# Gram blocks dealt anew, row writes moved to another queue, and Wv transposed in an earlier pass

### Which function is being tuned?

```python
xn = _layernorm(x)
# graph convolution
support = xn @ W
out = segment_sum(support[src] * edge_w[:, None], dst, num_segments=2500)
# mixer: 16 heads of 64; the norms are taken over the WHOLE of q and k
q = xn @ Wq.T + bq;  k = xn @ Wk.T + bk;  v = xn @ Wv.T + bv
q = q / norm(q);     k = k / norm(k)
s = sum(phi(q) * phi(k), -1)          # phi(t) = exp(weights @ t) * exp(-sum(t*t)/2) / sqrt(64)
mix = s * v / s
x = x + out + mix
x = x + bitlinear_ffn(_layernorm(x))  # ternary weights, 8-bit activations, silu(gate) * up
```

### What does the change do?

1. The Gram blocks are dealt anew: left four banks, right seven, eleven in all; the columns D to D+2 are now the end of longer segments; block (4, 4) shares a matmul with block (4, 0) by symmetry (columns 0 to 128 and 512 to 640). The banks go in rotation (`% 8`), and each is released by itself (`bank_ready`, `bank_done`).
2. The row writes (`xnT`) are issued by ScalarE; the first six weight tiles are loaded at the fourteenth Gram item; the first matrix's zero strips are spaced by Gram items.
3. Wv is loaded, transposed and written to DRAM (`wvT`) in the second half of the map pass; read back, it is split tile by tile while the last tile of the pass with W is multiplied.
4. The first two sources of the aggregation have buffers of their own and are split before the last tile of `z`; the load of the next A goes ahead, and loads of tiles that nobody reads are gone.
5. A Sqrt is run early; bdqk is made in four parts.

```diff
-G_LEFT = [(0, 0, 512, 0, 0), (0, 512, 1024, 1, 0), (1, 128, 640, 2, 0), (1, 640, EXT, 3, 0), (0, D, EXT, 3, 386)]
-G_RIGHT = [(2, 256, 768, 0, 0), (2, 768, EXT, 1, 0), (7, 896, EXT, 1, 258), (4, D, EXT, 1, 388), (3, 384, 896, 2, 0),
-           (3, 896, EXT, 3, 0), (6, 768, EXT, 3, 130), (4, 512, 1024, 4, 0), (5, 640, EXT, 5, 0)]
+G_LEFT = [(0, 0, 512, 0, 0), (0, 640, EXT, 1, 0), (1, 128, 640, 2, 0), (1, 640, EXT, 3, 0)]
+G_RIGHT = [(2, 256, 768, 0, 0), (2, 768, EXT, 1, 0), (7, 896, EXT, 1, 258), (3, 384, 896, 2, 0), (3, 896, EXT, 3, 0),
+           (6, 768, EXT, 3, 130), (4, None, 256, 4, 0), (4, 640, EXT, 5, 0), (5, 640, EXT, 6, 0)]
...
+    def bank_ready(eng, pos):
+
+        if pos >= 8 + NB:
+            eng.wait_ge(s_bs, pos - 8 - NB + 1)
+        elif pos >= 8:
+            eng.wait_ge(s_gev, GEV[pos - 8])
...
-        sp.wait_ge(s_st, 6)
+        sp.wait_ge(s_kout, 32)
+        for b in range(2):
+            load_key_rows(sp, b, b)
+        sp.wait_ge(s_gm, 14)
         for n in range(6):
             load_raw(n, s_raw[0])
-
-        for t in range(TILES):
-            sp.wait_ge(s_xev[t % 2], t // 2 + 1)
-            sp.dma_start(xnT_d[t].rearrange("p k r -> p (k r)"), XT[:, t % GT].rearrange("p k r -> p (k r)")).then_inc(s_xTout[t % GT], 16)
...
+            j = t - V_TURN
+            if 0 <= j < KT:
+                sp.wait_ge(s_vev, j + 1)
+                sp.dma_start(wvT_d[:, :, j * P:(j + 1) * P].rearrange("k p n -> p k n"),
+                             by_block(stage[:, j % 2, :])).then_inc(s_vout, 16)
...
         wait_stage4(sp)
+        load_next_A(1)
...
         for r in range(STRIPS):
-            if r >= 4:
-                pool.wait_ge(s_gm, r - 3)
+            if r:
+                pool.wait_ge(s_gm, min(3 * r, TILES))
             zero_strip(0, r)
...
+        def write_transposed(n):
+            act.wait_ge(s_xev[n % 2], n // 2 + 1)
+            act.dma_start(xnT_d[n].rearrange("p k r -> p (k r)"), XT[:, n % GT].rearrange("p k r -> p (k r)")).then_inc(s_xTout[n % GT], 16)
...
+        for k in range(KT):
+            if k == KT - 1:
+                sources_out(HALF - 1, 1)
+            else:
+                act.wait_ge(s_wk, k + 1)
+            act.wait_ge(s_wv[int(1 < k < 7)], v_in[k])
+            nc.scalar.activation(WH[:, k, :], v_rows[k], ACT.Copy).then_inc(s_vh, 1)
...
         low_of_sources(0, 0, 0)
+        low_of_sources(1, 1, 0)
         stage4_tile(9, 1)
-        low_of_sources(1, 1, 0)
...
         pe.wait_ge(s_norm, 1)
-        nc.tensor.matmul(PS[:, 7, 0:2], earlier[:, 0, :], norms[:, 0, :], start=True, stop=True).then_inc(s_norm, 1)
+        nc.tensor.matmul(PS[:, 1, 0:2], earlier[:, 0, :], norms[:, 0, :], start=True, stop=True).then_inc(s_norm, 1)
...
+        for t in range(V_TURN, TILES):
+            map_tile(t // 2, t % 2)
+            j = t - V_TURN
+            if j < KT:
+                pe.wait_ge(s_stage[j % 2], 32 + 16 * (KT // 2) + 16 * (j // 2) + 16)
+                if j >= 2:
+                    pe.wait_ge(s_vev, j - 1)
+                transposes(2 + j % 2, stage[:, j % 2, :]).then_inc(s_vtr, 1)
...
         for i in range(2):
             pe.wait_ge(s_xtl[i], 2 * HALF + 1)
             pe.wait_ge(s_supev[i], HALF)
-            tile_products(i, WH, WL, half_ready=rows_of_half if i == 0 else None)
+            tile_products(i, WH, WL, ready=s_vl if i == 0 else None)
```

More of the change, by code:

```diff
@@ L201, in layer_kernel @@
     xt = e2("xt", [P, 2, KT, ROWS])
-    xtH = [e2(f"xtH{i}", [P, KT, ROWS], F32R) for i in range(2)]
-    xtL = [e2(f"xtL{i}", [P, KT, ROWS], F32R) for i in range(2)]
+    xtH, xtL = zip(*[[e2(f"xt{x}{i}", [P, KT, ROWS], F32R) for x in "HL"] for i in range(2)])
+    e2s = zone("E2s", cursor["E2x"], cursor["E2x"] + 4 * 4 * KT * ROWS)
+    SH0, SL0, SH1 = [e2s(f"{n}_first", [P, D], F32R) for n in ("SH0", "SL0", "SH1")]
     e2b = zone("E2b", E_AT, END_AT)
@@ L332, in layer_kernel @@
     s_zx = sems("s_zx", 2)
+    s_vtr = sem("s_vtr")
+    s_vev = sem("s_vev")
+    s_vout = sem("s_vout")
+    s_wk = sem("s_wk")
+    s_vh = sem("s_vh")
+    s_vl = sem("s_vl")
+    s_bank = sem("s_bank")
     s_hi = sem("s_hi")
@@ L508, in _ @@
                     load_v_rows(j)
-        sp.wait_ge(s_wtr[0], 1)
+        sp.wait_ge(s_vl, 2)
         load_v_rows(7)
-        sp.wait_ge(s_wtr[0], KT // 2)
+        sp.wait_ge(s_vl, KT - 1)
         sp.dma_start(bvb[:, :], bv.rearrange("(o n) -> o n", o=1).to_broadcast([P, D])).then_inc(s_wT, 16)
-        for i in range(2):
-            sp.wait_ge(s_wtr[i], KT // 2)
+        sp.wait_ge(s_vl, KT)
         def load_x(t, i):
@@ L549, in stage4_tile @@
             sp.wait_ge(s_xtl[i], h + 2 * HALF + 1)
-            load_tile(nxt, i)
+            if not isinstance(h, int) or t + 2 < TILES:
+                load_tile(nxt, i)
+            elif i:
+                load_next_A(0)
             if chunk is None and isinstance(h, int) and t < 6:
@@ L562, in stage4_tile @@
             split_rows(sp, z_d[bass.ds(t * ROWS, ROWS), :], zx[:, i, :], s_xout[i])
[L563 to L566, removed]
+            if t + 2 < TILES:
+                sp.wait_ge(s_xout[i], h * 32 + 32)
+                load_x(nxt, i)
         for h in range(3):
@@ L698, in transposed_rows, with evacuate_gram @@
             nc.scalar.activation(XT[:, n % GT], by_block(two_banks(2 + n % 2))[:, :, 0:ROWS], ACT.Copy).then_inc(s_xev[n % 2], 1)
[L700 to L703, removed]
+        def write_transposed(n):
+            act.wait_ge(s_xev[n % 2], n // 2 + 1)
+            act.dma_start(xnT_d[n].rearrange("p k r -> p (k r)"), XT[:, n % GT].rearrange("p k r -> p (k r)")).then_inc(s_xTout[n % GT], 16)
+        def evacuate_gram(right, b):
+            bank_done(act, right, b)
+            for lo, hi, scale in (RIGHT_SCALES if right else LEFT_SCALES)[b]:
+                pos = b + right * NL
+                nc.scalar.activation(Gs[:, pos, lo:hi], PS[:, pos % 8, lo:hi], ACT.Copy, scale=scale).then_inc(s_gev, 1)
         act.wait_ge(s_const, 4)
@@ L727, in _ @@
                                      ACT.Copy).then_inc(s_ev0, 1)
+        write_transposed(TILES - 1)
         high_of_rows(TILES + 1)
-        act.wait_ge(s_gm, TILES)
         act.wait_ge(s_kout, 32)
-        evacuate_gram(LEFT_BANKS, LEFT_SCALES, 0, range(4))
+        for b in range(NL):
+            evacuate_gram(0, b)
         for n in range(TILES + 2, G_ITEMS):
@@ L750, in _ @@
             high_of_weights(0, j)
[L751 to L756, removed]
+        for b in range(NR):
+            evacuate_gram(1, b)
+            if b in (2, 4):
+                high_of_weights(0, 1 + b // 2)
         nc.scalar.activation(raw[:, KT:2 * KT, D:EXT], bias[:, 1], ACT.Copy).then_inc(s_ev0, 1)
@@ L788, in _, with sources_out @@
                 nc.scalar.activation(WH[:, t, :], stage[:, t % 2, :], ACT.Copy).then_inc(s_w2h, 1)
+            j = t - V_TURN
+            if 0 <= j < KT:
+                act.wait_ge(s_vtr, j + 1)
+                nc.scalar.activation(by_block(stage[:, j % 2, :]), by_block(two_banks(2 + j % 2)), ACT.Copy).then_inc(s_vev, 1)
             act.wait_ge(s_ta[i], t // 2 + 1)
             nc.scalar.activation(ex[0:ROWS, i, :], ex[0:ROWS, i, :], ACT.Exp).then_inc(s_ex[i], 1)
-        with act.Fori(0, HALF) as h:
+        def sources_out(h, i):
+            act.wait_ge(s_mm[i], h + PASS + 1)
+            nc.scalar.activation(S[0:ROWS, bass.ds(h * 2 + i, 1), :].rearrange("p o n -> p (o n)"),
+                                 two_banks(i)[0:ROWS], ACT.Copy).then_inc(s_supev[i], 1)
+        with act.Fori(0, HALF - 1) as h:
             for i in range(2):
                 high_of_tile(1 - i, h + PASS + i)
[L795 to L801, removed]
+                sources_out(h, i)
+        high_of_tile(1, HALF - 1 + PASS)
+        sources_out(HALF - 1, 0)
+        high_of_tile(0, HALF + PASS)
+        for k in range(KT):
+            if k == KT - 1:
+                sources_out(HALF - 1, 1)
+            else:
+                act.wait_ge(s_wk, k + 1)
+            act.wait_ge(s_wv[int(1 < k < 7)], v_in[k])
+            nc.scalar.activation(WH[:, k, :], v_rows[k], ACT.Copy).then_inc(s_vh, 1)
         with act.Fori(0, 3) as h:
@@ L817, in _ @@
                 nc.scalar.activation(fTb[:, i, :], PS16[:, 6 + i, :], ACT.Copy).then_inc(s_fT[i], 1)
-        for i in range(2):
-            high_of_tile(1 - i, 9 + 2 * HALF + i)
+        high_of_tile(1, 9 + 2 * HALF)
         def high_of_sources(s, i, m):
+            sh = SH[0:ROWS, i, :]
+            if isinstance(m, int) and m == 0:
+                sh = first_S[i][0][0:ROWS, :]
             act.wait_ge(s_pe5[i], m)
-            nc.scalar.activation(SH[0:ROWS, i, :], S[0:ROWS, bass.ds(s, 1), :].rearrange("p o n -> p (o n)"),
+            nc.scalar.activation(sh, S[0:ROWS, bass.ds(s, 1), :].rearrange("p o n -> p (o n)"),
                                  ACT.Copy).then_inc(s_s[i], 1)
@@ L840, in integers @@
```

(164 more changed lines are left out.)

100 lines of the change are left out of this document (52 added, 48 removed).

### What did one profiled run look like?

How to read it: one execution, slowest core, us unless ns; L and a number is a source line. 1 busy time by engine, 2 the same in 40 slices (tenths; PEclk the granted TensorE clock), 3 DMA queues, 4 the chain that set the end, 5 groups by cost and what they waited for, 6 DMA issues and landing times.

```text
span 1821.3 us, 23768 instructions
## 1 busy us (share of the span) xinstructions
PE 1705.3 (94%) x8178; PEld 1372.3 (75%) x8178; DVE 1097.2 (60%) x2537; ACT 513.7 (28%) x610; POOL 580.5 (32%) x392
## 2 busy tenths in 40 slices
PE   5199998899999999999999997999999999999797
PEld 5188987787777787877777775878878787776465
DVE  5176545346677776663566654458475674855764
ACT  3153221032211111112322222233333333333443
POOL 2013556835577777777665000000000000000000
PEclk9599999999999999999999998999999999999899
DMA  9898786324445566654887657224545244453455
GB/s 334 352 376 307 248 290 162 50 46 118 121 113 118 121 181 144 142 133 92 232 236 200 196 182 212 94 91 135 137 134 145 92 144 124 142 136 92 129 164 158
DMA packets 150388, 301.58 MB, mean 166 GB/s; under 512 B 60220, under 2 KB 86892, under 8 KB 150332
## 3 DMA queue, kind: packets, MB, share of 16 engines
q1 hardware_dynamic: 83576, 231.56, 39.7%
q0 software_dynamic: 61824, 52.62, 14.2%
q10 hardware_dynamic: 4932, 16.73, 3.5%
HBM read 203.80 MB, written 97.05 MB: 165 GB/s over the span
## 4 chain that ended last, share of the span: by engine, by line
PE 88%; DMA 3%; DVE 3%; SPq 3%; issue 1%; ACT 1%; DVEq 0%; ACTq 0%
PE PS L356 22%; PE PS L355 22%; PE PS L354 22%; PE PS L1280 5%; PE PS L1278 5%; PE PS L1281 5%; PE PS L1491 4%; PE PS L1516 2%; PE PS L1349 2%; DMA xnT<-XT 2%; DMA Aside<-A_dense 1%; SPq L98 1%; SPq L437 1%; PE PS L1294 1%; ACT hqT L884 1%
## 5 line engine op out<-in xcount | busy, mean ns | idle before, releaser
L662 POOL DMA_INDIRECT A_dense<-wtot,cell x336 | 537.0, 1598 | 278.3 <-DMA A_dense<-wtot,cell 129.6
L354 PE MATMUL PS<-SL,AH 125*125 125x512 f32 x800 | 316.2, 395 | 12.8 <-DVE AL L1125 12.8
L355 PE MATMUL PS<-SH,AL 125*125 125x512 f32 x800 | 317.4, 397 | 0.0
L356 PE MATMUL PS<-SH,AH 125*125 125x512 f32 x800 | 316.9, 396 | 0.0
L354 PE MATMUL PS<-WL,xtH 128*125 128x512 f32 x640 | 252.6, 395 | 2.7 <-DVE WL L1062 2.7
L356 PE MATMUL PS<-WH,xtH 128*125 128x512 f32 x640 | 252.4, 394 | 0.0
L355 PE MATMUL PS<-WH,xtL 128*125 128x512 f32 x640 | 252.2, 394 | 0.0
L1122 DVE TENSOR_TENSOR SL<-S,SH 125x1024 fp32r<-125x1024 f32 x100 | 122.4, 1224 | 167.1 <-ACT SH L823 166.9
L823 ACT ACTIVATE SH<-S 125x1024 fp32r (+1 forms) x100 | 106.0, 1060 | 312.6 <-PE PS L356 312.6
L354 PEld LDWEIGHTS PS<-SL,AH 125*125 125x125 f32 x800 | 149.2, 186 | 53.4 <-DVE AL L1125 15.1
L355 PEld LDWEIGHTS PS<-SH,AL 125*125 125x125 f32 x800 | 149.6, 187 | 37.4
(11 more groups left out here) (172 smaller groups left out, 2577.5 us busy)
## 6 DMA issues: line engine op xcount, KB each, us to landing
A_dense<-zeros POOLq DMA_DIRECT2D x40, 1280.0 KB, 9.5
xt<-xnT SPq DMA_DIRECT2D x62, 500.0 KB, 6.2
Araw<-A_dense SPq DMA_DIRECT2D x100, 250.0 KB, 2.7
Aside<-A_dense SPq DMA_DIRECT2D x100, 250.0 KB, 2.9
keyrow<-key_rows SPq DMA_DIRECT2D x42, 512.0 KB, 3.7
ewrow<-weight_rows SPq DMA_DIRECT2D x42, 512.0 KB, 5.6
xnT<-XT SPq DMA_DIRECT2D x20, 500.0 KB, 8.5
zx<-in_x SPq DMA_DIRECT2D x22, 448.0 KB
```

The costliest lines, as they stand in the source:

```text
L354: nc.tensor.matmul(o, lh, rl, start=start, stop=False)
L355: nc.tensor.matmul(o, ll, rh, start=False, stop=False)
L356: return nc.tensor.matmul(o, lh, rh, start=False, stop=stop)
L662: pool.indirect_dma_start(cells[m], bass.IndirectOffsetOnAxis(cell[:, col:col + 1], 0), wtot[:, col:col + 1], None, compute_op=ALU.add).th ...
```

### How fast was the old version?

| | |
|---|---|
| time, median of 3 runs | 1821.58 us (1817.36 to 1825.88) |
| time of the profiled execution | 1823.07 us |
| its span | 1821.3 us |
| mean granted TensorE clock | 0.975 |
| TensorE (PE) busy | 1705.3 us, 94% |
| VectorE (DVE) busy | 1097.2 us, 60% |
| ScalarE (ACT) busy | 513.7 us, 28% |
| GpSimd (POOL) busy | 580.5 us, 32% |
| the chain that ended last | PE 88%, DMA 3%, DVE 3%, SyncE's queue 3%, issue 1%, ACT 1% |

### Faster or slower?

Change in run time: -4.8%.

The changed kernel takes 1733.65 us (median of 4 runs, 1732.54 to 1735.67), against 1821.58 us: the ratio of the runs is 0.952, with a 95% interval from 0.949 to 0.955. One more run of the kernel before took 3440.29 us and is left out of the ratio.

A forecast was written before the change was run, and what follows sets the result against it. TensorE was taken to bound the kernel (1705 us busy of 1821). Terms 34 + 13 + 9 + 4 + 8 = 68 us, plus 3 us for no half-clock restart, gave 1821.6 - 71, about 1750 us, range 1736 to 1770.

The forecast's parts named there:

- largest term: The start of the left Gram pass: 34 us back from TensorE's 36.6 us wait for XT.
- the aggregation's start: First sources of the aggregation: an 8.9 us wait for the first source's split; early buffers give back about 8 us.
- The start: Left Gram pass: first row write on ScalarE's own queue lands in a few us; 34 us back, plus 3 us half clock.
- The Gram columns: Gram passes: two two-column segments go, 128 columns move right; 12 us over 30 left items, about 1 us right.
- The borders between Gram passes: Between Gram passes: banks released one by one, in rotation, save 9 us of 8.3 and some 7 us of waits.
- Wv: Wv's stretch: TensorE idle 5.9 us, 4 us gained; transposes moved into the map pass gain nothing.
- The rival that would have made it slower: Crowded start: twenty row writes stall ScalarE, 3.93 us each, 79 us in all; about 1840 us; chance of slower 0.02.
- the four small terms: Terms behind the start: Gram columns 13 us, Gram borders 9 us, Wv 4 us, aggregation's start 8 us.

### Why the prediction missed low

It forecast 1750 us (1736 to 1770), and the kernel took 1733.65. The direction and the largest term were right; the gain is 87.9 us, and 71 were forecast. The largest term was some 4 us too large, and every term behind it was too small, by some 20 us together, so the miss would have been larger without that luck. The step that failed most is the aggregation's start: 8 us counted, 15.6 found.

**The start: right, a little too large.** The prediction gave back 34 us of a 36.6 us stop of TensorE plus 3 us of half clock. With the whole start undone alone (row writes behind x and six weight tiles on SyncE's queue, zero strips unspaced) the kernel took 1766.6 us, 32.9 us more, and the stop was back at 37.4 us. This is the main cause of the outcome, over a third of the gain, and it is mostly the queue: of the 32.9 us, 27.0 are gone (1739.6 us) once the writes have a queue of their own and the weight tiles are held back, with the strips still unspaced. The writes on SyncE's queue alone cost 12.1 us, with the six weight tiles ahead of them 18.4 us, while those weight tiles cost 0.1 us when the writes went by ScalarE's queue. The Trainium skill, "DMA: Bandwidth & Descriptors", section "Queues, rings and completion order", says that each DMA engine takes turns between the queues it has work for and consumes one queue in order. The runs agree: behind x on SyncE's queue the first row write took 27.5 us to land, on ScalarE's queue 9.5 us, and 9.2 us there with 3 MB more on SyncE's. The same page says under "Issuing engines are not separate DMA queues" that starting DMAs from several engines only saves the time on the sequencer, which is usually small. Here it was not small: SyncE came to the first write at 52.3 us in the kernel before, ScalarE at 23.9 us in the changed one. And it was not all: with the writes alone moved back to SyncE's queue, the first was issued 6.7 us later but landed 24.7 us later (58.1 against 33.4 us). For one urgent transfer behind a backlog the measurement decides against "only".

The stop is not gone. The DMA engines are as full in the left pass as they were (share 1.00, before 0.96), ScalarE waits for the writes for 13.9 us, and 5.1 us of it reach TensorE. The prediction had the write land "in a few us"; the first took 9.5 us, and one on the changed kernel's chain 20.9 us. TensorE's wait for XT fell by 31.5 us, not by 34.

**The Gram columns: the term of 13 us was mis-sized.** Dealing the blocks as before, alone, cost 18.1 us, and the distances of matmul starts say 24 us if nothing else were the limit. The prediction priced three two-column matmuls by the gap up to the next transposes (0.23 us) and gave a left item 0.40 us and a right one next to nothing. Measured are 0.52 us and 0.15 us (2.96 to 2.44, 4.35 to 4.20). The missing piece is the matmul behind the narrow ones: it takes 0.32 us to the next start in place of 0.23. The Trainium skill, "TensorE: Matmul & The Clock Gate", section "LDWEIGHTS (loading the stationary operand)", gives a weight load in ns as its columns divided by 1.2; for 128 columns that is an estimate of 107 ns. The trace fits it: the second and third two-column matmuls start 0.11 us apart, the price of a weight load and not of two columns. That the late matmul waits for its weights too is argued, not shown.

**The borders between Gram passes: 9 us counted, some 12 found.** The prediction counted 9 us for releasing the banks one by one. What was found rests on the traces alone: no run puts the old release back. TensorE's idle time fell by 2.4 us in the right pass and by 4.7 us over Wq and Wk, the stretch of the norms by 3.6 us and the fold by 1.9 us (with the old dealing the fold was 1.6 us longer, so part of that is not the banks).

**Wv: 4 us counted, 8.6 found (14.7 + 0.9 - 7.0: its own pass, the pass with W, less the transposes that moved into the map pass).** The prediction let the transposes gain nothing and took 4 us of 5.9 us of idle time, without a reason for the rest. The idle time is gone whole. Besides, the transposes were dearer at the border: from the first of them (849.7 us) to the first product with all of Wv split (869.0 us) TensorE did 24 product matmuls (5.6 us), waited 5.8 us, and the 64 transposes took the other 8.0 us, against 7.0 us in the map pass, where nobody waits for them. The rest, about a microsecond each in the passes with W and Wv, no run here explains, and no run undoes this part by itself.

**The aggregation's start: 8 us counted, 15.6 found. This was the largest miss, and here the wait was misread too.** TensorE waited there for 12.8 us in 4 waits. The prediction took the longest, 8.9 us, for the split of the first source, to be cured by early buffers, and left out the others. TensorE stood still for 3.3 us before the first source: that is the split. The 8.9 us stand before the fifth source and end with a load of its part of A, which was issued late and landed 13.6 us later; the cure is that this load goes out sooner. The early splits help with that, since they free A's buffers for it, but so do its new place in SyncE's order and the loads that are gone from in front of it. Behind both waits matmuls ran at 1.2 GHz (0.43 us to the next start against 0.23): eight behind the wait of 3.3 us and ten behind the long one, some 3.6 us more. In the changed kernel the same stretch has 1.0 us of waits and a granted clock of 1.00. With the old order, the shared buffers and the late loads of A put back, but the unread loads left out, the kernel took 1745.3 us: 11.7 of the 15.6 us. The other 3.9 us fit the loads that nobody reads, since the wait came back as 5.5 us and not 8.9; that part is read from the traces and was not run by itself.

**The rival that would have made it slower** was that issuing writes stalls ScalarE as it stalls SyncE, up to 3.93 us each. It did not come: the twenty issues on ScalarE took 0.33 us (median) and 0.53 us at most.

In sum, by stage: the left pass gained 38.7 us where about 43 were forecast, the other Gram stages 27.8 where about 16 were, Wv 8.6 for 4, the aggregation 15.6 for 8. Three of the four small terms share a habit: a stretch was priced by TensorE's longest or total idle time, or by the matmuls that go, and what runs late or at half clock around them was left out. At the aggregation a wait was also put down to the wrong work.

### What carries over to other kernels?

A transfer on which an engine hangs should not share a queue with bulk loads: here the same bytes ahead cost 6 us in the same queue and nothing in another, and bulk traffic that can wait (zero fills, later weights) should be paced, since the parts multiply (5.9 us alone, 14.5 us behind the shared queue). Price a small matmul by the distance from the start before it to the start after the next one, not by its columns. When a wait is to be removed, look up on the chain what ended it (the row named a split, and it was a load), take the row's total and its count, add what runs at a lower granted clock behind it, and compare the whole length of the stage, not only its idle part.

### What did the runs show of the hardware that was not expected?

- Three two-column matmuls and their after-effect cost 0.34 us, more than a 512-column one (0.23 us).
- Six loads of 0.5 MB in a start in which the DMA engines are fully busy changed the time by 0.1 us as long as no transfer that TensorE hung on stood behind them in the same queue; behind them in it, 6.3 us.
- A stop of 37 us costs more than itself: TensorE's clock is granted at half during it (0.50 from 50 to 80 us with the whole start undone) and matmuls behind it still run at half rate. At the start of the aggregation a stop of 8.9 us had the same effect, and so had one of only 3.3 us: from 1096 to 1100 us of the kernel before the granted clock is 0.57, and eight matmuls start 0.43 us apart.
- A queue costs an urgent transfer twice. With the loads ahead of it SyncE came to the first row write at 52.3 us, and the write landed 28.2 us later; on ScalarE's queue it was issued at 23.9 us and landed 9.5 us later.
